# Graph attention and routed experts on one core: half-precision parts for the projections, a listed routing, adjacency loads three tiles ahead

**Profile.** One profiled execution on the slowest core, in us unless ns is written; L12 is line 12 of the kernel. 1 busy time (PEld: TensorE's weight loads), 2 busy tenths in 40 slices (PEclk: granted clock), 3 DMA queues, 4 the chain that ended last, 5 costly groups with the idle time before them and its releaser, 6 DMA issues.

```text
span 1639.5 us, 32780 instructions
## 1 busy us (share of the span) xinstructions
PE 1442.8 (88%) x12526; PEld 670.0 (41%) x12527; DVE 1051.2 (64%) x2247; ACT 952.5 (58%) x1133; POOL 1005.3 (61%) x533
## 2 busy tenths in 40 slices
PE   5598799999999999999888899999999974539996
PEld 2243344444444444432643233333333322527775
DVE  4366577767677776731647788888888429724553
ACT  2243588888888888899040166666666750113222
POOL 3000288888878888889186177777767887343332
PEclk9799999999999999999996699999999995569999
DMA  9923402020201112020176002121110036131110
GB/s 213 302 83 102 118 8 59 8 59 8 59 26 40 34 39 59 1 91 7 31 252 180 7 9 41 37 44 21 35 28 9 15 81 159 52 103 50 53 47 10
DMA packets 76921, 105.72 MB, mean 64 GB/s; under 512 B 36604, under 2 KB 53950, under 8 KB 76064
## 3 DMA queue, kind: packets, MB, share of 16 engines
q1 hardware_dynamic: 53296, 60.17, 13.8%
q0 software_dynamic: 19088, 38.72, 9.8%
q10 hardware_dynamic: 4384, 4.72, 0.9%
HBM read 82.91 MB, written 31.82 MB: 70 GB/s over the span
## 4 chain that ended last, share of the span: by engine, by line
PE 76%; DVE 11%; POOL 5%; issue 3%; DMA 3%; ACT 2%; SPq 0%; DVEq 0%; POOLq 0%; ACTq 0%
PE ps L1171 19%; PE ps L1075 13%; PE ps L1270 12%; PE ps L1119 7%; PE ps L1057 5%; POOL arena L731 4%; DVE amax L1677 4%; PE ps L1133 3%; PE ps L1443 2%; PE ps L1435 2%; PE ps L1354 2%; PE ps L1437 2%; PE ps L1067 2%; PE ps L1436 1%; DVE arena L1752 1%
## 5 line engine op out<-in xcount | busy, mean ns | idle before, releaser
L731 POOL TENSOR_TENSOR arena<-arena 128x1024 f32<-128x1024 f32 x208 | 491.8, 2364 | 265.2 <-ACT arena L955 238.7
L1171 PE MATMUL ps<-arena 128*64 128x512 f16 (+1 forms) x3072 | 388.0, 383 | 19.8 <-DVE amax L1563 14.4
L1563 DVE CUSTOM_DVE_ANT_0 arena<-ps,arena 128x512 bf16<-128x512 f32 x512 | 341.0, 691 | 90.9 <-PE ps L1171 90.2
L778 POOL TENSOR_TENSOR arena<-arena 128x1024 f32<-128x1024 f32 x128 | 302.1, 2377 | 134.0 <-ACT arena L903 120.9
L1677 DVE TENSOR_REDUCE amax<-ps 128x1 f32<-128x512 f32 x512 | 335.1, 689 | 71.0 <-PE ps L1075 67.6
L903 ACT ACTIVATE arena<-ps 128x1024 f32<-128x1024 f32 x256 | 261.6, 1025 | 192.3 <-PE ps L1075 187.0
L1075 PE MATMUL ps<-arena 96*32 96x512 f16 (+1 forms) x4096 | 300.4, 397 | 20.3 <-DVE amax L1677 10.6
L1171 PEld LDWEIGHTS ps<-arena 128*64 128x64 f16 (+1 forms) x3072 | 171.8, 109 | 315.9 <-issue 135.1
L955 ACT ACTIVATE arena<-ps 128x1024 f32<-128x1024 f32 x256 | 261.2, 1020 | 64.3 <-PE ps L1171 58.3
L933 ACT ACTIVATE ps<-arena 128x1024 f32<-128x1024 uint8 x258 | 265.1, 1028 | 10.8 <-PE ps L1221 2.7
L1270 PE MATMUL ps<-arena 128*64 128x512 f32 x1024 | 265.3, 597 | 4.4 <-ACT arena L955 4.1
(11 more groups left out here) (160 smaller groups left out, 1435.4 us busy)
## 6 DMA issues: line engine op xcount, KB each, us to landing
arena<-in_L_ffn_W POOLq DMA_DIRECT2D x32, 512.0 KB, 4.5
arena<-in_adj POOLq DMA_DIRECT2D x16, 512.0 KB, 20.5
arena<-gnn_q SPq DMA_DIRECT2D x21, 256.0 KB, 4.9
gnn_q<-arena SPq DMA_DIRECT2D x16, 256.0 KB, 7.0
gnn_k<-arena SPq DMA_DIRECT2D x16, 256.0 KB, 4.4
gnn_v<-arena ACTq DMA_DIRECT2D x16, 256.0 KB, 4.4
arena<-gnn_v SPq DMA_DIRECT2D x8, 512.0 KB, 6.0
arena<-in_L_ffn_W POOLq DMA_DIRECT2D x16, 256.0 KB, 6.1
```

The source lines that it names most:

```text
L731: pool.tensor_tensor(total, first, A.p[:, n % RING, :], ALU.add).then_inc(A.s.summed, 1)
L778: pool.tensor_tensor(F.sum[:, qp, g // 2 % 2, :], tiles[0], tiles[1], ALU.add).then_inc(F.s.summed, 1)
L1171: m = pe.matmul(bank[c:c + A.dim, :], weights[:, c:c + A.dim], moving, start=start, stop=stop, skip_group_check=onto)
L1563: nc.vector.tensor_tensor_reduce(out=A.junk[:, u % 2, :], in0=bank, in1=mask_rows[:, qt, mb * BLOCK:(mb + 1) * BLOCK], scale=1.0, scalar=- ...
```

**Timings so far.**

| | us |
|---|---|
| median of 3 runs (lowest, highest) | 1642.0 (1641.84, 1643.19) |
| the profiled execution: its own time, its span | 1641.26, 1639.5 |
| busy: TensorE, VectorE, GpSimd, ScalarE | 1442.8, 1051.2, 1005.3, 952.5 |
| TensorE busy in 1300-1320, 1360-1380, 1380-1400, 1440-1460 (20 us each) | 16.57, 7.09, 6.83, 0.00 |

**Computes.**

```python
def gnn(n, adj):                      # n = layernorm(x)
    adj = maximum(adj, eye(N))
    k, q, v = (einsum('nj,hjk->hnk', n, W) for W in (Wks, Wqs, Wvs))
    a = softmax(einsum('hqk,hmk->hqm', q, k) / 8 - 1e16 * (1 - adj))
    return einsum('hqm,hmk,hko->qo', a, v, Wo)
def ffn(x):                           # x = layernorm(x + gnn)
    q, k, v = x @ Wq + bq, x @ Wk + bk, x @ Wv + bv
    o = attention(q, k, v) @ Wo + bo
    t = layernorm(x + o) * ln1_g + ln1_b
    probs = softmax(t @ gate_W + gate_b)
    idx, gw = argmax(probs), max(probs)
    y = gelu(t @ W1[idx] + b1[idx]) @ W2[idx] + b2[idx]
    return y * gw
x = x + gnn(layernorm(x), adj)
out = x + ffn(layernorm(x))
```

**Change tried.** The input of the projections and their weights are held as a high and a low f16 part, and each f32 product becomes three f16 products. ScalarE writes the high part of the turned input, VectorE the low one, and GpSimd splits the weights. The adjacency loads from the fourth on wait for the mask tile three before. The residual with its bias is made by GpSimd during the second attention; the second norm of the first half is done on ScalarE, scale and shift are applied behind the turn, and the turns begin beside the output projection. The scatter to DRAM is gone: a product of two 0/1 matrices lists the token and the gate of each slot, and the slots' rows are gathered from a DRAM copy of residual and normed rows, up to six ahead.

```diff
+        nTh, nTl = (at(kb, [P, KC, N], F16) for kb in (164, 172))
 # SyncE
-            sp.dma_start(x1_d.rearrange("(t p) d -> p t d", p=P), xs).then_inc(s_x1, 16)
+            sp.dma_start(rows_d[:, 0:D].rearrange("(t p) d -> p t d", p=P), xs).then_inc(s_x1, 16)
...
-            sp.wait_ge(s_placed, 16 * T)
+            for t in range(0, T, 2):
+                sp.wait_ge(s_normed[t // HALF], t % HALF + 2)
+                sp.dma_start(rows_d[t * P:(t + 2) * P, D:2 * D]..., ts[:, t:t + 2, :]).then_inc(s_norm_stored, 16)
 # GpSimd
+            def split_weights(w, parts, n):
+                pool.tensor_copy(parts[:, 0, :, :], w).then_inc(s_w_parts, 1)
+                pool.wait_ge(s_w_parts, 2 * n + 1)
+                pool.tensor_tensor(parts[:, 1, :, :], w, parts[:, 0, :, :], ALU.subtract).then_inc(s_w_parts, 1)
             for t in range(T):
+                if t == 3:
+                    for n, (w, loaded) in enumerate(((gwq, s_wq), (gwk, s_wk), (gwv, s_wv))):
+                        pool.wait_ge(loaded, 16 * KC)
+                        split_weights(w, gws[n], n)
+                if t >= 3:
+                    pool.wait_ge(s_mask, t - 2)
                 pool.dma_start(mask_rows[:, t, :], adj[t * P:(t + 1) * P, :]).then_inc(s_adj[t], 16)
-            pool.dma_start(sorted_d..., unused_rows...).then_inc(s_zero, 16)
...
+            def base_of(t):
+                pool.tensor_scalar(xs[:, t, :], xs[:, t, :], mv[:, t, 0:1], rstd[:, t:t + 1], ALU.subtract, ALU.mult)
+                pool.tensor_tensor(xs[:, t, :], xs[:, t, :], bias_o, ALU.add).then_inc(s_base, 1)
             for s in range(F_END):
...
+                if s % 8 == 7 and s // 8 < T:
+                    base_of(s // 8)
-            for t in range(T):
-                pool.indirect_dma_start(out=sorted_d, out_offset=...slot_row[:, t:t + 1]..., in_=token_rows[:, t, :])
+            def load_rows(j):
+                if j >= ROWS:
+                    pool.wait_ge(s_y, j - ROWS + 3)
+                pool.indirect_dma_start(out=rows_in[:, j % ROWS, :], in_=rows_d, in_offset=tokens_of(j), ...)
+            for j in range(ROWS):
+                load_rows(j)
 # ScalarE
-                    nc.scalar.activation(nT[:, :, u * 256:(u + 1) * 256], ...).then_inc(s_evA, 1)
+                    nc.scalar.activation(nTh[:, :, u * 256:(u + 1) * 256], ...).then_inc(s_in_hi, 1)
+            for t in range(HALF):
+                nc.scalar.activation(ts[:, t, :], ts[:, t, :], ACT.Identity, bias=neg_mean[:, t:t + 1],
+                                     scale=rstd[:, t:t + 1]).then_inc(s_normed[0], 1)
+            turned_out(0)          # turned_out(t): two Identity with ln_cols as scale and bias
+            turned_out(1)
+            root(1)
+            for t in range(2, T):
+                turned_out(t)
 # TensorE
-                    m = pe.matmul(ps[...], w[:, kc, c * P:(c + 1) * P], nT[:, kc, b * BLOCK:(b + 1) * BLOCK], ...)
+                    pe.matmul(bank, high, in_h, start=kc == 0, stop=False)
+                    pe.matmul(bank, high, in_l, start=False, stop=False)
+                    m = pe.matmul(bank, low, in_h, start=False, stop=kc == KC - 1)
...
+            for t in range(T):
+                pe.wait_ge(s_place_part, t // (T // A_PARTS) + 1)
+                m = pe.matmul(ps[:, 4, 0:2 * SLOTS], at_place[:, t, :], at_slot[:, t, :], start=t == 0, stop=t == T - 1)
 # VectorE
+                    nc.vector.tensor_tensor(nTl[:, :, cols], ps[...], nTh[:, :, cols], ALU.subtract).then_inc(s_evA, 1)
...
-                nc.vector.scalar_tensor_tensor(out=ts[:, t, :], in0=xs[:, t, :], scalar=rstd1[:, t:t + 1], in1=ps[...], ...)
-                nc.vector.scalar_tensor_tensor(out=ts[:, t, :], in0=ts[:, t, :], scalar=shift[:, t:t + 1], in1=bias_o, ...)
+                nc.vector.tensor_tensor(ts[:, t, :], ps[:, t % 4, 0:D], xs[:, t, :], ALU.add)
...
-                for t in tiles_of_half:
-                    nc.vector.scalar_tensor_tensor(out=ts[:, t, :], ..., scalar=mv2[:, t, 0:1], in1=ln_g, ...)
-                for t in tiles_of_half:
-                    nc.vector.scalar_tensor_tensor(out=ts[:, t, :], ..., scalar=rstd[:, t:t + 1], in1=ln_b, ...)
+            for t in range(HALF, T):
+                nc.vector.tensor_scalar(ts[:, t, :], ts[:, t, :], mv2[:, t, 0:1], rstd[:, t:t + 1],
+                                        ALU.subtract, ALU.mult).then_inc(s_normed[1], 1)
```

More of the change, by code:

```diff
@@ L133 @@
 NORM_STEPS = NORM_ROOT + 5
-ROUTE_EXP, ROUTE_ONE_HOT, ROUTE_ROWS, ROUTE_DONE = 2, 6, 37, 41
-ROW = D + 2
+ROUTE_EXP, ROUTE_ONE_HOT, ROUTE_DONE = 2, 6, 43
+A_PARTS = 4
+ROWS = 6
 def fused_graph_ffn(nc, x, adj, gW, fW, out):
@@ L198, in fused_graph_ffn @@
         slot_of = at(22, [P, SLOTS, EXPERTS], F32)
+        at_place = at(124, [P, T, P], F32)
+        at_slot = at(136, [P, T, 2 * SLOTS], F32)
+        of_slot = at(23, [P, T, SLOTS], F32)
         b1_rows = at(25, [EXPERTS * FC, P], F32)
@@ L276, in fused_graph_ffn @@
         G.d, G.s = scratch("gnn", 512), attention_sems("gnn")
+        G.s.v_stored = [sem(f"gnn_v_stored{i}") for i in range(2)]
+        G.s.rest = [sem(f"gnn_rest{i}") for i in range(2)]
+        G.s.primed = sem("gnn_score_banks_primed")
+        G.s.masked = sem("gnn_score_banks_masked")
+        G.s.tail = sem("gnn_last_two_summed")
         G.ka = [at(124 + 16 * i, [P, N], F16) for i in range(2)]
@@ L325, in fused_graph_ffn @@
         F.bank, F.banks = 4, 4
-        F.wq, F.wk, F.wv = fwq, fwk, fwv
+        F.wq, F.wk, F.wv = fws
         bq_cols = sb("bq_cols", [P, 2], F32)
@@ L337, in fused_graph_ffn @@
         gate = sb("gate", [P, T], F32)
[L338 to L341, removed]
+        row_of = sb("row_of", [P, 3, T], I32)
+        row_part = sb("row_part", [P, 2, T], F32)
+        token_number = sb("token_number", [P, T], F32)
+        place_iota = sb("place_iota", [P, P], F32)
+        slot_token = sb("slot_token", [P, SLOTS], I32)
+        gates = sb("gates", [P, SLOTS], F32)
+        ln_cols = sb("ln_cols", [P, 2, KC], F32)
+        neg_mean = sb("neg_mean", [P, T], F32)
         slot_expert = sb("slot_expert", [P, SLOTS], I32)
@@ L360, in fused_graph_ffn @@
         s_fw = sem("ffn_weights_in")
+        s_fw_qkv = sem("ffn_projection_weights_in")
+        s_w_parts = sem("projection_weights_split")
+        s_in_hi = sem("turned_input_high_out")
         s_adj = [sem(f"adj_in{t}") for t in range(T)]
@@ L378, in fused_graph_ffn @@
         s_ln2 = sem("second_norm")
-        s_shift = sem("first_norm_factors_kept")
-        s_centred = sem("centred_tile")
+        s_base = sem("residual_with_bias")
+        s_neg_mean = sem("negative_means_scaled")
+        s_normed = [sem(f"normed_tiles_half{i}") for i in range(2)]
         s_sqrt2 = sem("second_norm_root")
-        s_h = sem("hidden_tile")
         s_hT = sem("hidden_turned")
@@ L391, in fused_graph_ffn @@
         s_b1_out = sem("b1_turned_out")
-        s_zero_in = sem("unused_rows_written")
-        s_placed = sem("tokens_placed")
-        s_sorted_in = [sem(f"sorted_in{i}") for i in range(2)]
+        s_slot_part = sem("slot_columns")
+        s_place_part = sem("place_columns")
+        s_listed = sem("slot_lists_full")
+        s_lists = sem("slot_lists_out")
+        s_norm_stored = sem("normed_rows_stored")
+        s_rows = [sem(f"slot_rows_in{i}") for i in range(ROWS)]
+        s_h_in = sem("slot_rows_scaled")
         s_sT = sem("sorted_turned")
@@ L424, in fused_graph_ffn, with turned_bank @@
         FD_QK = 2 * 2 * NB
+        def turned_bank(t):
+            return ps[:, (4, 7)[t % 2], 0:D]
         def projected_beside(t):
@@ L735, in _ @@
             add_probabilities(G)
+            pool.wait_ge(s_fw_qkv, 16 * 3)
+            pool.wait_ge(G.s.pv, RING + HEADS * UNITS)
+            pool.wait_ge(G.s.evac, 2 + 2 * HEADS)
+            for n, w in enumerate((fwq, fwk, fwv)):
+                split_weights(w, fws[n], 3 + n)
             def load_weights(n, src, width):
@@ L783, in high_in @@
                     .then_inc(s_w2h[c // (W // 2)], 16)
+            def base_of(t):
+                if t == 0:
+                    pool.wait_ge(s_x1, 16)
+                    pool.wait_ge(F.s.nx, T)
+                    pool.wait_ge(s_fw, 16 * 7)
+                pool.tensor_scalar(xs[:, t, :], xs[:, t, :], mv[:, t, 0:1], rstd[:, t:t + 1], ALU.subtract, ALU.mult)\
+                    .then_inc(s_base, 1)
+                pool.wait_ge(s_base, 2 * t + 1)
+                pool.tensor_tensor(xs[:, t, :], xs[:, t, :], bias_o, ALU.add).then_inc(s_base, 1)
             for s in range(F_END):
@@ L811, in _ @@
                     load_weights(n + 2, second_weights(c + 2), D)
[L813 to L827 removed]
+            pool.wait_ge(s_lists, 1)
+            pool.wait_ge(s_norm_stored, 16 * T // 2)
+            def tokens_of(j):
+                return bass.IndirectOffsetOnAxis(ap=slot_token[:, j:j + 1].bitcast(U32), axis=0)
+            def load_rows(j):
+                if j >= ROWS:
```

(173 more changed lines are left out.)

107 lines of the change are left out of this document (33 added, 74 removed).

**Predicted.** It took the start as bound by one transfer then TensorE, norm and routing by a VectorE and GpSimd chain, experts by TensorE. Terms 12 + 19 + 9 + 3 - 6 - 2 + 43 = 78 us gave 1564 us, from 1538 to 1592.

**Outcome.** Faster: a run takes 3.3% less time than it did.

The changed kernel takes 1587.45 us (median of 4 runs, 1585.14 to 1593.44), the kernel before 1642.6. The ratio is 0.9669, with a 95% interval from 0.9641 to 0.9698. The profiled execution took 1588.89 us with a span of 1587.2 us, against 1639.5 before: 52.3 us to account for.

What follows compares the result with a forecast made beforehand.

Steps and rivals of the forecast that it cites:

- Norm: Norm after the second attention: centring of half the tiles (7.16 us), scaling and a residual operation leave VectorE's chain; about 30 us gained.
- Routing: First scatter to first slot's turn, 24 us before: comparisons, sixteen small products and one gather should need 11, saving 13.
- First transfer: At the start, the transfer of 18.23 us should take about 6 with only three adjacency tiles ahead, 12 less.
- the low part of the input: Turned input's low part puts VectorE behind each transpose: 3 us lost in each layer, 6 in all.
- Graph layer's projections: Graph layer's loop: blocks of six products fall from 1.82 to about 1.23 us, giving 19 us; the values give 3.
- Second layer's projections: Second layer: 16 blocks of six products, each about 1.23 us instead of 1.82, give back 9 us.
- GpSimd's extra work in the second attention: Second attention: GpSimd's extra residual work costs perhaps 2 us.
- The experts: Last stage: stays bound by TensorE, with no gain counted.
- The strongest way to end slower: Adjacency pace: loads land late among the stores, 13 tiles each wait 7 us more; about 1655 us; slower has chance 0.03.

**Why the prediction was right in its range and wrong in four of its terms.**

It said 1564 us, from 1538 to 1592; measured 1587.45. It forecast a gain of 78 us, and the profiled spans gained 52.3. The main cause of the gain is the norm after the second attention, 83.10 to 42.81 us, and that is for the larger part waits between two engines that were taken away: with GpSimd's sixteen weight subtractions left out of the kernel before, its norm stage takes 58.92 us. So 24.2 of the 40.3 us are time that VectorE stood blocked, and 16.1 (58.92 less 42.81) are what the rest of the change brought there: fewer operations, half of the norm on ScalarE and turns beside the projection. How the 16.1 divide, no run shows.

That the time fell into the range is partly luck. The norm gave 10.3 us more than expected, by a cause that the prediction didn't have; without them the kernel would have taken about 1598 us, above the range.

- **Norm, 30 us expected, 40.3 measured.** The mechanism was half right. It counted the operations that leave VectorE's chain, and took their lengths of before as work. The bias addition of the residual averaged 1272 ns in the kernel before and 485 ns with GpSimd's subtractions left out: most of it was waiting. The centring, priced at 7.16 us for eight tiles, averaged 835 ns a tile and 481 with them left out. Putting that one bias addition back into the changed kernel cost the stage 22.3 us, 7 of them its own work.
- **Routing, 13 us gain expected, 4.1 lost.** This is the step that failed worst: it took GpSimd's weight parts as something that occupies GpSimd's queue until 66 us behind the attention, and not as something that holds VectorE. The faster norm moved the routing into that time. Its links, 0.15 to 0.3 us each in the kernel before, took up to 2.77. With the subtractions left out the new routing needs 22.96 us instead of 36.44. Against the 32.36 of the kernel before that would have been a gain of 9.4, so of the 17.1 us that are missing 13.5 are GpSimd's doing and 3.6 an optimistic price of the list; its sixteen small products, one of three things in the 11 us foreseen, took 7.04 us alone, at a granted clock of 0.50.
- **First transfer, 12 us expected less 3 for the low part of the input, 1.5 lost.** The transfer did fall, from 18.23 to 8.52 us, and with all adjacency loads issued at once it is 17.76 again. But a wait's end counts, not its length: the first projection started 9.65 us later, where 3 had been allowed. The splits of the weights on GpSimd held VectorE's norm; moved to ScalarE and VectorE they let the first projection start at 30.61 us, 5.4 earlier, and the attention 6.5 earlier.
- **Graph layer's projections, 22 us expected with the values, 15.8 measured.** Right: ten of the 32 blocks run before the first transfer has landed, which is outside this stage, and the 22 others are 13 us by the prediction's own price, 16 with the values. The loop's tile took 7.27 us where it took 8.55.
- **Second layer's projections, 9 us expected, 3.2 measured.** The products took 0.43 us each until 819.3 us and 0.22 from there on: TensorE was busy only 10.71 of the 20 us from 800 to 820, its mean granted clock there was 0.57, and of its two levels, 1.2 and 2.4 GHz, it began at the slow one. Behind the products stand stores and loads of DRAM which the change leaves as they were. With four buffers instead of two, so that no projection waits for a store, the stage took 41.9 us instead of 43.5 and the kernel 1585.68 us, so that wait is 1.6 us of what is missing. In that run the projections took 23.1 us where they took 29.3 before, and the stores and loads behind them 18.8 where they took 17.5. Of the 23.1, eleven products at the slow clock are about 2.3 (an estimate from 0.43 and 0.22 us). Ahead of the projections the stage lost 2.7 us, about the 3 foreseen for the low parts of the input, and VectorE's norm is lengthened there beside GpSimd's weight splits in both kernels.
- **GpSimd's extra work in the second attention, 2 us expected,** cost nothing: 469.49 us against 470.16. **The experts** stayed as they were, 178.8 against 179.4.
- **The strongest way to end slower** was late adjacency loads; the pace did the opposite. With all loads issued at once the kernel took 1596.4 us, ratio 0.9729 [0.9701, 0.9757] to the kernel before.

The Trainium skill, SBUF — State Buffer, section "Who interferes with whom", states that VectorE and GpSimd share a pair of ports as an exclusive lock, which a VectorE instruction with two operands in SBUF needs, as do copies and `tensor_scalar` in their faster modes, while a GpSimd instruction that reads SBUF holds it to its end; reductions, and outside those modes instructions with at most one operand in SBUF, don't need it. The traces agree: 1272 ns with GpSimd's subtractions and 485 without for two SBUF operands, 466 and 467 ns for the same shape with one operand in PSUM, 0.29 us for a reduction inside a subtraction, 932 against 436 ns for `tensor_scalar`, and short instructions that, lengthened, end within 0.2 us of one of GpSimd's.

**What to carry to other kernels.**

Before a VectorE instruction's length is taken as work, compare it with the shortest of its shape: 1.27 us of mean against 0.48 was GpSimd's doing, and an operand in PSUM was enough to be rid of it. Work that is moved to GpSimd, or a chain that a speed-up moves beside GpSimd's work, is priced by what it does to VectorE there, not by GpSimd's idle time. And a transfer that is made shorter gains only as far as what asks for it doesn't come later.

**What the runs showed that was not expected.**

With the low operand of the second expert layer's third product replaced by the high one, same count and shapes, the experts took 158.3 us instead of 179.4 in the kernel before, and 157.2 instead of 178.8 in the changed one. In the changed kernel, the granted clock was 1.00 from 1440 to 1500 us in both forms, TensorE was busy 57.2 and 57.1 of the 60 us, but its trace has 620 products in the one and 719 in the other. In the chain from 1500 to 1510 us the second layer's first product of each step takes mostly 0.18 us with the low operand and 0.11 without it; the two behind it take 0.11 in both. Why was not tried and stays open.
